# Four-layer gated model on one core: the causal mask of the rotary grouped attention laid into the scores' PSUM banks by ScalarE instead of by an identity product

**Trace summary.** How to read it: one execution, slowest core, us unless ns; L and a number is a source line. 1 busy time by engine, 2 the same in 40 slices (tenths; PEclk the granted TensorE clock), 3 DMA queues, 4 the chain that set the end, 5 groups by cost and what they waited for, 6 DMA issues and landing times. The chain is left out here.

```text
span 2796.4 us, 37952 instructions
## 1 busy us (share of the span) xinstructions
PE 2341.9 (84%) x10760; PEld 1457.3 (52%) x10760; DVE 1438.9 (51%) x3533; ACT 1092.5 (39%) x3344; POOL 603.1 (22%) x846
## 2 busy tenths in 40 slices
PE   4959999999788868878999999999544478868899
PEld 2436766767545434434666666666322244435675
DVE  4961111111245557755666665666577667762233
ACT  1012222212145535544555555555322167651232
POOL 3712222222113310003333333333000000004012
PEclk8959999999999989999999999999866689989899
DMA  7000000000210000000000000000200000021141
GB/s 289 0 2 9 9 6 6 6 6 6 82 54 0 0 3 0 0 6 1 1 0 0 0 0 0 0 0 0 108 0 0 2 5 5 4 77 54 61 124 60
DMA packets 40626, 68.82 MB, mean 25 GB/s; under 512 B 6752, under 2 KB 34401, under 8 KB 39265
## 3 DMA queue, kind: packets, MB, share of 16 engines
q1 hardware_dynamic: 37472, 59.44, 6.1%
q0 software_dynamic: 3072, 8.39, 0.9%
HBM read 51.30 MB, written 16.52 MB: 24 GB/s over the span
## 5 line engine op out<-in xcount | busy, mean ns | idle before, releaser
L808 DVE TENSOR_TENSOR moe_hid<-moe_act_g,moe_pU 128x384 f32<-128x384 f32 x128 | 70.9, 554 | 443.6 <-ACT moe_act_g L780 443.6
L780 ACT ACTIVATE moe_act_g<-moe_pG 128x384 f32<-128x384 f32 x128 | 62.7, 490 | 424.8 <-PE moe_pU L735 424.8
L714 POOL TENSOR_TENSOR moe_hidw<-moe_hid,moe_data_w_all 128x384 f32<-128x384 f32 x128 | 105.7, 826 | 427.0 <-DVE moe_hid L808 420.2
L1964 ACT ACTIVATE l2x_prob<-l2x_pS,l2x_nb,l2x_rms_q 128x256 f32<-128x256 f32 x256 | 142.5, 565 | 133.4 <-DVE l2x_nb L2112 133.4
L735 PE MATMUL moe_pG<-big,moe_xT 128*128 128x384 f32 x512 | 187.5, 489 | 4.1 <-POOL moe_xT L702 4.1
L756 PE MATMUL moe_pO<-big,moe_hT 128*128 128x256 f32 x768 | 186.8, 379 | 0.0
L735 PE MATMUL moe_pU<-big,moe_xT 128*128 128x384 f32 x512 | 186.6, 487 | 0.0
L967 PE MATMUL l2x_pQ<-big,l2x_xT 128*128 128x512 f32 x320 | 155.1, 607 | 13.7 <-POOL l2x_cT L2041 10.9
L756 PEld LDWEIGHTS moe_pO<-big,moe_hT 128*128 128x128 f32 x768 | 136.0, 190 | 13.2
L2109 DVE TENSOR_REDUCE l2x_negmax<-l2x_pS 128x2 f32<-128x512 f32 x128 | 87.8, 686 | 98.1 <-PE l2x_pS L1853 95.3
L735 PEld LDWEIGHTS moe_pU<-big,moe_xT 128*128 128x128 f32 x512 | 97.7, 191 | 68.4 <-issue 1.1
(11 more groups left out here) (456 smaller groups left out, 5188.8 us busy)
## 6 DMA issues: line engine op xcount, KB each, us to landing
route_x<-l3f_zero SPq DMA_DIRECT2D x1, 4992.0 KB, 16.3
l3f_xg<-route_x SPq DMA_DIRECT2D x39, 128.0 KB, 2.2
route_y<-l3f_y SPq DMA_DIRECT2D x39, 128.0 KB, 1.7
big<-in_f_gu SPq DMA_DIRECT2D x1, 4096.0 KB, 15.3
big<-in_e_gate SPq DMA_DIRECT2D x1, 3072.0 KB, 20.0
big<-in_e_up SPq DMA_DIRECT2D x1, 3072.0 KB, 20.6
big<-in_e_down SPq DMA_DIRECT2D x1, 3072.0 KB, 27.5
moe_lanes<-in_l2f_lanes SPq DMA_DIRECT2D x16, 192.0 KB, 2.8
```

The costliest lines, as they stand in the source:

```text
L714: pool.tensor_tensor(hidw[c % 2][:].rearrange("p (e i) -> p e i", e=n), hid[c % 2][:].rearrange("p (e i) -> p e i", e=n), bc(w, chunk // n ...
L1964: ins = act.activation(prob[g % 2][:, h, :], pS[j][:, (h % 2) * 2 * P:(h % 2 + 1) * 2 * P], ACT.Exp, scale=rms_q[g][:, h:h + 1], bias=nb[: ...
```

**Timings so far.**

| what | value |
|---|---|
| median of three runs | 2796.85 us (2792.53 to 2802.59) |
| the profiled execution | 2799.83 us, span 2796.4 us |
| whole span: TensorE, VectorE, ScalarE, GpSimd busy | 84%, 51%, 39%, 22% |
| stretch 1280 to 1980 us (this stage, but for its first and last moments): TensorE matmul busy | 666.83 of 700 us |
| same stretch: VectorE, ScalarE, GpSimd busy | 433.98, 381.10, 227.72 us |
| same stretch: granted clock of TensorE | 1.00 of full speed |
| L1850, the mask's identity products (128 of them) | 34.9 us busy, 273 ns each |

**Task.**

```python
q = rms_norm((x @ wq).reshape(B, L, 16, 128)); k = rms_norm((x @ wk).reshape(B, L, 4, 128))
k_ctx = rms_norm((h_ctx_kv @ wk_ctx).reshape(B, T, 4, 128)); v, v_ctx = ...
q, k = rotary(q), rotary(k)
k_full = jnp.repeat(jnp.concatenate([k_ctx, k], axis=1), 4, axis=2)      # v_full likewise
causal = jnp.where(j > i, -jnp.inf, 0.0)
mask = jnp.concatenate([jnp.zeros((L, T)), causal], axis=1)              # 128 x 256
scores = einsum('blhd,bmhd->bhlm', q, k_full) * scale + mask
out = einsum('bhlm,bmhd->blhd', softmax(scores), v_full).reshape(B, L, 2048) @ wo
```

**Change tried.** TensorE no longer makes the two identity products of a slot. ScalarE copies the mask (bf16, 128 x 512, zeros for the context keys included) into each bank once that bank's exponentials are done: into `pS0` after the first half's exponentials and the evacuation of `pP0`, into `pS1` after the squares and an evacuation of keys or queries, ahead of the evacuation of `pOT`. The scores' products wait for it by a new semaphore. Before the first slot TensorE writes each bank once by a product with `start=True`, and ScalarE lays the first two masks.

```diff
--- before.py
+++ after.py
@@ -1763,7 +1763,8 @@
         eps128 = ph.sb("eps128", [P, 4])
         names = ("const_in", "tables", "cT_ready", "proj_ps", "sq_done", "mul_done", "rms_steps", "add_done",
                  "krows_ready", "turned", "turn_read", "v_ps", "v_read", "sc_ps", "max_steps", "nb_ready", "exp_done",
-                 "rec_ready", "prob_ready", "pT_ps", "pT_read_a", "pT_read_v", "ot_ps", "ot_read", "out_ps", "added")
+                 "rec_ready", "prob_ready", "pT_ps", "pT_read_a", "pT_read_v", "ot_ps", "ot_read", "out_ps", "added", "banks_set",
+                 "mask_put")
         S = {n: ph.sem(n) for n in names}
         spare = G["spare"]
         block = ph.block()
@@ -1845,10 +1846,8 @@
             def scores(b, p, g):
                 N = 4 * b + g
                 pe.wait_ge(S["turn_read"], 6 * b + g + 3)
-                after(pe, S["exp_done"], 2 * N)
                 for j in range(2):
-                    pe.matmul(pS[j][:].rearrange("p (h a k) -> p h a k", h=2, a=2)[:, :, 1, :], lhsT=G["identb"][:],
-                              rhs=mask[:, :, 1, :], start=True, stop=True)
+                    pe.wait_ge(S["mask_put"], 2 * N + j + 1)
                     for h in range(2):
                         last = pe.matmul(pS[j][:, h * 2 * P:(h + 1) * 2 * P], lhsT=qT[g % 2][:, 2 * j + h, :],
                                          rhs=kT[p][:, g, :, :].rearrange("p a k -> p (a k)"), start=False, stop=True,
@@ -1884,6 +1883,9 @@
                     last.then_inc(S["pT_ps"], 1)
 
             def prepare0():
+                for j in range(2):
+                    pe.matmul(pS[j][:], lhsT=G["ident"][:], rhs=W["l2_wk"][:, 0, :], start=True,
+                              stop=True).then_inc(S["banks_set"], 1)
                 nm.tensor(pe, 0, 0)
                 proj(0, 0, 0)
                 proj(0, 0, 1)
@@ -1976,7 +1978,21 @@
                 act.activation(probT[:, :, 0:2, :], pP[0][:].rearrange("p (h a t) -> p a h t", h=2, a=2),
                                ACT.Copy).then_inc(S["pT_read_a"], 1)
 
+            def put_mask(j):
+                act.activation(pS[j][:].rearrange("p (h a k) -> p h a k", h=2, a=2), mask[:],
+                               ACT.Copy).then_inc(S["mask_put"], 1)
+
+            def next_mask(b, g, j, last):
+
+                if not (last and g == 3):
+                    act.wait_ge(S["exp_done"], 2 * (4 * b + g) + j + 1)
+                    put_mask(j)
+
             def prepare0():
+                act.wait_ge(S["const_in"], 96)
+                for j in range(2):
+                    act.wait_ge(S["banks_set"], j + 1)
+                    put_mask(j)
                 nm.scalar(act, 0, 0)
                 squares(0, 0, 0)
                 squares(0, 0, 1)
@@ -1991,6 +2007,7 @@
                 exps(b, g, 0)
                 if at_least(b, g, 1):
                     probs(*before(b, p, g, 1))
+                next_mask(b, g, 0, last)
                 exps(b, g, 1)
                 if g == 2:
                     evacuate(b, p, 5)
@@ -2000,6 +2017,7 @@
                     squares(b + 1, 1 - p, 1 if g == 2 else 3)
                 if g >= 2 and not last:
                     evacuate(b + 1, 1 - p, g - 2)
+                next_mask(b, g, 1, last)
                 if at_least(b, g, 1):
                     values(*before(b, p, g, 1))
                 if g < 2:
```

**Predicted.** TensorE was taken to bound the stage, 667 of 700 us busy. Slot 0's gain and the losses in slots 1 to 3 summed to 1.5 us lost a sequence, times 15 to 16 about 23 us: 2819 us, range 2801 to 2834.

**After the run.** Run time went up by 0.74%.

The changed kernel took 2818.82 us (median of ten runs, 2816.26 to 2825.9) against 2799.41 us for the kernel before in the same comparison: a ratio of 1.0074, 95% interval 1.0064 to 1.0085, so about 20 us slower. The span of the profiled execution grew from 2796.4 to 2816.8 us.

The account below looks back on a forecast made before the run.

Parts of the forecast that it names:

- The dropped products: Two TensorE identity products a slot removed: 0.11 us each, 128 of them giving back 14 us at most.
- The copies: Two ScalarE mask copies of 128x512 added a slot, counted at 0.5 us each; ScalarE has room, but in order.
- Slot by slot: Per sequence: slot 0 gains 0.2 us; slot 1 loses 0.4, slot 2 0.5, slot 3 0.5 + 0.3 us.
- the evacuation of the keys: Slot 3: claimed as a ScalarE evacuation TensorE already waits for; the slot's loss was put at 0.5 + 0.3 us.
- The term that was mis-sized: Slot 3, second mask copy ahead of the values' product's evacuation: 0.3 us lost, as ScalarE idles only 0.25 us there.
- The scores do not wait for the masks: TensorE's scores: no wait expected, since ScalarE lays masks ahead of evacuations that TensorE awaits anyway; no size given.
- The strongest other way: Rival: ScalarE's delay is absorbed and the 14 us are kept, 2783 us; faster by over 0.3% had chance 0.13.

**Why the prediction was right.**

The main cause: the first of ScalarE's two mask copies in a slot stands between the two halves' exponentials, and so delays by 0.5 us the squares and evacuations that TensorE waits for in three of the four slots of every sequence. A slot is the work on one key head, and there are four in each of the 16 sequences. With both copies moved behind the last evacuation of the slot, and nothing else changed, the kernel took 2795.0 us in place of 2818.8; with only the first moved, 2796.0 us. In the profiles, a sequence between the first and the last took 44.84 us before and 46.24 us after, and 44.50 us with both copies moved, as without any mask. So opening a bank by TensorE costs 0.34 us a sequence, and by ScalarE, at the right place, nothing that these sequences show.

Point by point:

- **The dropped products are worth next to nothing.** The prediction priced an identity product at 0.11 us of TensorE's time, from two starts in the timeline and not from its 0.27 us duration, 14 us in all, and then said that three slots of four would not get it, as their waits end by a projection or by VectorE. With the products taken out of the kernel before and no mask in their place, the ratio was 0.9999 (0.9989 to 1.0008), and slots 2 and 3 kept their lengths of 11.3 us. Slot 1 was not quite as the prediction had it: it gained 0.11 us, one product's worth. TensorE's waits from 1300 to 1950 us of that kernel were 33.7 us, against 26.1 before: TensorE was 95% busy in this stage, and taking work from it mostly made it wait longer. The Trainium skill, in "Perfetto Trace Analysis", section "Optimization Strategy", advises to look, on the engine that one optimises, for the gaps and for what blocks it there. This case agrees: what ended the 33 us of gaps in 700 us decided, and not the 667 us of matmuls.
- **The copies cost by their place, not by their load.** The prediction counted 0.5 us for one; the trace of the changed kernel has 0.52 us between the start of a copy and that of the exponential behind it. By the Trainium skill, "ScalarE: Activation LUTs", section "What ACT_TABLE_LOAD costs", an activation with immediate scale and bias takes 186 ns and 0.833 ns for each element of a lane, and neighbours overlap by about 93 ns; for 512 elements that is an estimate of 612 ns, and a step of 519 ns. The trace agrees for the first copy of a slot (0.60 and 0.52 us); the second took 0.63 to 0.67 us. Added to the kernel before and writing where nobody reads, the copies cost 1.77 us in each middle sequence and 29.6 us of stage time; moved to ScalarE's idle time, the same number of copies cost a middle sequence nothing against the kernel without any mask (44.50 us in both). The stage was still 3.6 us longer (694.0 against 690.4), and both parts of that lie at its ends. 2.0 us are in the last sequence, where TensorE waited 1.3 us for a mask at each of the last two slots' scores (without a mask, 0.7 us for queries at one of them). 1.6 us are in the first, where the granted clock was 0.50 from 1294.5 to 1297.9 us. It fell at the end of a wait of 2.4 us for GpSimd; the kernel without a mask has the same wait and kept 1.00.
- **Slot by slot.** Forecast were a gain of 0.2 us in slot 0, and losses of 0.4, 0.5 and 0.8 us in slots 1, 2 and 3. Measured were a gain of 0.16 (10.72 to 10.56) and losses of 0.43 (10.89 to 11.32), 0.48 (11.28 to 11.76) and 0.68 us (11.30 to 11.98): 1.43 us a sequence where 1.5 were forecast. In the middle sequences alone it was a gain of 0.23 us and losses of 0.41, 0.52 and 0.69 us, 1.40 in sum. By the experiments these 1.40 us are 1.57 us for the first copy and 0.17 for the second, less 0.34 for the dropped products.
- **One wait was read into the profile before.** The prediction named the evacuation of the keys among the things that TensorE already waited for in slot 3. No wait is put down to it before the change; it appeared with the copies, as 6.4 us from 1300 to 1950 us, and it was there with copies that nobody reads, too (6.2 us). The half microsecond of that slot was forecast all the same.
- **The term that was mis-sized** is the second copy's. The prediction gave it 0.3 us in slot 3, where the evacuation of the values' product had only 0.25 us of idle time ahead of it. With the first copy moved away and the second in its place, slot 3 was 0.16 us longer than with both moved, so the term was about twice too large.
- **The scores do not wait for the masks**, as predicted: no wait of TensorE in this stage of the changed kernel is put down to a mask copy.
- **The total** is nearer to the forecast of 2819 us than the reasoning earned. The prediction added 23 us to a base of 2796.85 us; in ten runs the kernel before stands at 2799.41 us (in another 25 at 2797.62), and the loss is 19.4 us in the timed medians and 22.2 us in the stage of the profile. The base was 2.6 us too low and the loss 3.6 us too high, and by luck the two cancelled.

The strongest other way, that ScalarE's delay would be absorbed and 14 us kept, is ruled out on both sides: the delay was not absorbed where the copies stood, and with it taken away the gain was not 14 us but 0.14% (interval 0.03% to 0.25%), about 4 us by the ratio and 2.6 us by the medians.

What stays open: the second copy was never moved alone, so its 0.16 us are known only with the first one out of the way. Why the granted clock fell in the first sequence of some profiles and not of others stays open too. And the 5.4 us that the stage gains without a mask are in the profile alone: the profiled run of that kernel was the fastest of its ten (2794.23 against a median of 2797.08 us), the one before was above its median (2799.83 against 2797.62 us).

**What to carry to other kernels.**

An engine at 54% (ScalarE had 381 of 700 us) still has no room at a given place in its program: before work is moved to it, find in its timeline a stretch in which it waits, behind the last thing that another engine needs from it, and put the work there. Price what is taken from a nearly full engine by asking of each of its waits what ends it: where the end comes from elsewhere, the saving turns into waiting, here 26.1 to 33.7 us. Slot lengths from the starts of one repeated instruction show such trades far below what whole runs tell apart, if the repeats are listed one by one: here the means over all 16 sequences gave the late copies a cost of 0.1 us in slots 1 and 2 that no middle sequence has.

**What the runs showed of the hardware.**

The copy of 128x512 from bf16 took 629 ns in the mean when it wrote PSUM and 656 ns when it wrote SBUF, at the same places (all copies from 1280 to 1980 us; ScalarE groups of the changed kernel, then of the kernel before with the copies added, into SBUF tiles that nobody reads):

```profile
L1982 ACT ACTIVATE l2x_pS<-l2x_mask 128x512 f32<-128x512 bf16 x122 | 76.7, 629 | 0.0
...
L1983 ACT ACTIVATE l2x_idle_copy<-l2x_mask 128x512 f32<-128x512 bf16 x120 | 78.7, 656 | 0.0
```

By the Trainium skill, "ScalarE: Activation LUTs", section "Step-by-step: what each stage is for", PSUM is the quicker destination of an activation. The traces agree, by 27 ns in the mean; but where the next instruction did not wait, it started 0.52 us behind the copy in both kernels, so the order of ScalarE moved no faster.

The part of the program behind this stage, which no kernel changes, took 820.0 us in the profile before, 820.5 after, and 822.1 to 825.0 in those of the experiments (span less the start of the last slot's scores). The kernel with added copies has the 825.0, which is 5 of the 35 us that its timed runs lost. So a stage that is 5.4 us shorter in one profile, as without the mask, can leave the timed runs where they were, and stage lengths and timed medians should be read beside each other.
